# A router and the end of the second attention interleaved anew, in a fused two-layer kernel on one core

## The diff under test

- The shared expert's up weights (ws1, ws3) are issued ahead of the experts' weights, and no longer wait for the last scores. To give them room, the keys and values of the second attention (kb1, va) and the weights behind them lie 2048 elements further on in their buffer.
- The variances of the router's first two groups are taken in the step of tile 11 (of 0 to 15), their reciprocal roots after the denominators of tile 10 and no longer of tile 13, and their eight norms in pairs at the ends of the steps of tiles 12, 13 and 14, the last pair after the residual of tile 14.
- On TensorE the transposes of group 0 stand ahead of the projection of tile 13, those of group 1 ahead of the last projection, in other PSUM banks (4 and 5 where it was 2 and 3). The first up product of the shared expert is split: its first half stands inside the last tile's transposes, its second behind the last projection.
- ScalarE's and VectorE's programs are ordered to match. The amount of computation is the same.

```diff
@@ -54,6 +54,7 @@
 LATE_ROWS = [(2, 0), (2, 1), (3, 0), (3, 1), (2, 2), (3, 2), (2, 3), (3, 3)]
 BLOCKS = [(0, 0), (1, 1), (2, 2), (3, 3), (1, 0), (2, 1), (3, 2), (4, 3)]
 BW = 2 * HD
+KB0 = 2 * (D // P) * F
 
 F32 = mybir.dt.float32
 BF16 = mybir.dt.bfloat16
@@ -244,10 +245,10 @@
             mybir.dt.uint8).rearrange("p (b s) -> p b s", b=B)
         wsum = cut(masks, 1360, [PAIRS]); shift = cut(masks, 1376, [PAIRS])
 
-        kb1 = cut(late, 0, [B, 2, PW])
+        kb1 = cut(late, KB0, [B, 2, PW])
         csum = cut(late, B * 2 * PW, [KD, NG])
-        va = cut(late, B * 2 * HALF, [B, 2 * len(BLOCKS), BW])
-        lw = B * 2 * HALF + B * 2 * len(BLOCKS) * BW
+        va = cut(late, KB0 + B * 2 * PW, [B, 2 * len(BLOCKS), BW])
+        lw = KB0 + B * 2 * PW + B * 2 * len(BLOCKS) * BW
         wq1s = cut(late, lw, [KD, D]); wo1s = cut(late, lw + 512, [KD, D])
         wk1s = cut(late, lw + 1024, [KD, D]); wv1s = cut(late, lw + 1536, [KD, D])
         odd = cut(late, B * 2 * PW + KD * NG, [2])
@@ -407,13 +408,12 @@
 
             sp.wait_ge(q["f_bt"], 4 + len(LATE_ROWS))
             sp.wait_ge(q["ld_va"], 16 * len(list(value_pieces())))
+            sp.dma_start(sw13[:, 0, :, :], ws1.rearrange("(k p) n -> p k n", p=P)).then_inc(q["ld_sh"], 16)
+            sp.dma_start(sw13[:, 1, :, :], ws3.rearrange("(k p) n -> p k n", p=P)).then_inc(q["ld_sh"], 16)
             for e in range(NE):
                 sp.dma_start(w13[:, e, 0, :, :], w1[e].rearrange("(k p) n -> p k n", p=P)).then_inc(q["ld_w13"], 16)
                 sp.dma_start(w13[:, e, 1, :, :], w3[e].rearrange("(k p) n -> p k n", p=P)).then_inc(q["ld_w13"], 16)
 
-            sp.wait_ge(q["a_sc"], 4 * T)
-            sp.dma_start(sw13[:, 0, :, :], ws1.rearrange("(k p) n -> p k n", p=P)).then_inc(q["ld_sh"], 16)
-            sp.dma_start(sw13[:, 1, :, :], ws3.rearrange("(k p) n -> p k n", p=P)).then_inc(q["ld_sh"], 16)
             sp.wait_ge(q["a_pv"], T)
             sp.dma_start(sw2, ws2.rearrange("(f p) d -> p f d", p=P)).then_inc(q["ld_sh2"], 16)
 
@@ -576,8 +576,8 @@
                 denominators(t)
                 if t == 1:
                     update(11, (1,))
-                if t in (4, 8, 13):
-                    reciprocal_roots({4: 7, 8: 8, 13: 9}[t])
+                if t in (4, 8, 10):
+                    reciprocal_roots({4: 7, 8: 8, 10: 9}[t])
             reciprocal_roots(10)
 
             pool.wait_ge(q["r_zero"], 16 * SLOTS)
@@ -1091,8 +1091,6 @@
                 step1(i, 0)
                 step1(i, 1)
             step1(TB - 1, 0)
-            step1(TB - 1, 1, nxt=False)
-
 
             def router_xt(o, bank):
                 pe.wait_ge(q["r_xn"], 4 * o + 4)
@@ -1113,21 +1111,6 @@
                 for j in range(4):
                     last = tr(ps[:, 7, P * j:P * j + P], lgT[:, P * j:P * j + P])
                 last.then_inc(q["r_lgx"], 1)
-
-            trans_p(TB - 1, 1, "a", "_exp", (0,))
-            inverses(TB - 1, 0)
-            pe.wait_ge(q["a_exp"], T + 1)
-            trans_p(TB - 1, 1, "a", "_exp", (1, 2))
-            projection(TB - 1, 3)
-            pv1(TB - 1, 1)
-
-            pe.wait_ge(q["a_sub"], 4 * T)
-            router_xt(0, 0)
-            pe.wait_ge(q["a_pt"], 3 * T)
-            inverses(TB - 1, 1)
-            router_xt(1, 2)
-            projection(TB - 1, 4)
-
 
             def s_up(o, f, parts_of=range(2)):
                 n = 4 * o + f
@@ -1150,11 +1133,32 @@
                     last.then_inc(q["s_y"], 1)
 
 
+            scores1(TB - 1, 1)
+            trans_p(TB - 1, 0, "a", "_exp", (0,))
+            inverses(TB - 1, -1)
+            trans_p(TB - 1, 0, "a", "_exp", (1, 2))
+            pe.wait_ge(q["a_sub"], 4 * T - 2)
+            router_xt(0, 0)
+            projection(TB - 1, 2)
+            pv1(TB - 1, 0)
+            trans_p(TB - 1, 1, "a", "_exp", (0,))
+            inverses(TB - 1, 0)
+            pe.wait_ge(q["a_exp"], T + 1)
+            trans_p(TB - 1, 1, "a", "_exp", (1,))
             pe.wait_ge(q["ld_sh"], 32)
             pe.wait_ge(q["r_ev"], 2)
-            s_up(0, 0)
+            s_up(0, 0, (0,))
+            trans_p(TB - 1, 1, "a", "_exp", (2,))
+            projection(TB - 1, 3)
+            pv1(TB - 1, 1)
+            inverses(TB - 1, 1)
+            pe.wait_ge(q["a_pt"], 3 * T)
+            router_xt(1, 4)
+            projection(TB - 1, 4)
+            s_up(0, 0, (1,))
+            pe.wait_ge(q["a_sub"], 4 * T)
+            s_up(0, 1)
             pe.wait_ge(q["r_ev"], 4)
-            s_up(0, 1)
             pe.wait_ge(q["a_res"], T)
             router_xt(2, 6)
             s_up(0, 2, (0,))
@@ -1484,12 +1488,15 @@
                         last = copy(pt[k % 2][0:LASTK, c0 + 1, :], bank[0:LASTK, P:2 * P])
                     last.then_inc(q[pre + "_pt"], 1)
 
+            def exp_half(i, k, pre, scale, n):
+                t = 2 * i + k
+                act.wait_ge(q[pre + "_sub"], 3 * t + 2 + n if pre == "n" else 4 * t + 2 + 2 * n)
+                part = sc[k % 2][:, HK // 2 * n:HK // 2 * n + HK // 2]
+                nc.scalar.activation(part, part, ACT.Exp, scale=scale).then_inc(q[pre + "_exp"], 1)
+
             def exps_in_halves(i, k, pre, scale):
-                t = 2 * i + k
                 for n in range(2):
-                    act.wait_ge(q[pre + "_sub"], 3 * t + 2 + n if pre == "n" else 4 * t + 2 + 2 * n)
-                    part = sc[k % 2][:, HK // 2 * n:HK // 2 * n + HK // 2]
-                    nc.scalar.activation(part, part, ACT.Exp, scale=scale).then_inc(q[pre + "_exp"], 1)
+                    exp_half(i, k, pre, scale, n)
 
             def exps(i, k, pre, scale):
                 t = 2 * i + k
@@ -1737,23 +1744,26 @@
                 step1(i, 0)
                 step1(i, 1)
             step1(TB - 1, 0, xn1=False)
-            step1(TB - 1, 1, nxt=False, xn1=False)
-            ev_pt(TB - 1, 1, "a", (0,))
-            widen(TB - 1, 0)
-            ev_inverses(TB - 1, 0)
-            ev_pt(TB - 1, 1, "a", (1, 2))
-            widen(TB - 1, 1)
-
 
             def ev_router(o, bank):
                 for m in range(KD):
                     act.wait_ge(q["r_tx"], 2 * o + m + 1)
                     copy(xT[o][:, m, :], ps[:, bank + m, :]).then_inc(q["r_ev"], 1)
 
+            widen(TB - 1, -1)
+            ev_pt(TB - 1, 0, "a", (0,))
+            ev_inverses(TB - 1, -1)
+            ev_pt(TB - 1, 0, "a", (1, 2))
+            exp_half(TB - 1, 1, "a", HD ** -0.5, 0)
             ev_router(0, 0)
+            exp_half(TB - 1, 1, "a", HD ** -0.5, 1)
+            widen(TB - 1, 0)
+            ev_pt(TB - 1, 1, "a", (0,))
+            ev_inverses(TB - 1, 0)
+            ev_pt(TB - 1, 1, "a", (1, 2))
+            widen(TB - 1, 1)
             ev_inverses(TB - 1, 1)
-            ev_router(1, 2)
-
+            ev_router(1, 4)
 
             def s_silu(o, f):
                 n = 4 * o + f
@@ -2295,18 +2305,23 @@
             soft(5, 0, "a", lambda: between(5, -2, 8))
             res1(5, -2)
             recip1(5, -1)
+            variances(9)
             step1(5, 1)
-            for n in range(2 * TB - 4, 2 * TB - 2):
+
+            tiles_of = [[t + j for t in GROUPS[2 * n:2 * n + 2] for j in range(4)] for n in range(2)]
+
+            def routed(a, z):
+                normed(10, tiles_of[0][a:z], lambda t: xn4[:, t, :], "r_xn")
+
+            for n in range(2 * TB - 4, 2 * TB - 1):
                 step1(0, n)
-
-            tiles_of = [[t + j for t in GROUPS[2 * n:2 * n + 2] for j in range(4)] for n in range(2)]
-
-            step1(TB - 1, 0)
-            variances(9)
-            soft(TB - 1, 1, "a", lambda: between(TB - 1, -1), whole=False)
+                routed(2 * (n - 2 * TB + 4), 2 * (n - 2 * TB + 5))
+            soft(TB - 1, 1, "a", lambda: att1(TB - 1, -1), whole=False)
             res1(TB - 1, -1, True)
+            recip1(TB - 1, 0)
+            norm_stats(tile_of(TB - 1, -2))
             norm_stats(tile_of(TB - 1, -1))
-            recip1(TB - 1, 0)
+            att1(TB - 1, 0)
             s3 = sc[1].rearrange("p (h t) -> p h t", h=H)
             dve.wait_ge(q["a_exp"], T)
             dve.wait_ge(q["a_rden"], T - 1)
@@ -2314,10 +2329,9 @@
             dve.wait_ge(q["a_exp"], T + 1)
             v.tensor_reduce(den[:, 8:H], s3[:, 8:H, :], AX.X, ALU.add).then_inc(q["a_den"], 1)
             recip1(TB - 1, 1)
-            att1(TB - 1, 0)
-            normed(10, tiles_of[0], lambda t: xn4[:, t, :], "r_xn")
             res1(TB - 1, 0, last=True)
             norm_stats(tile_of(TB - 1, 0))
+            routed(6, 8)
             att1(TB - 1, 1)
             res1(TB - 1, 1, last=True)
             norm_stats(tile_of(TB - 1, 1))
```

## What the kernel has to compute

```python
x = x + tanh(g_xattn[0]) * L0_xattn(layernorm(x), ctx, ...)
x = x + tanh(g_ffn[0]) * L0_ffn(layernorm(x), ...)
x = x + tanh(g_xattn[1]) * L1_xattn(ctx, layernorm(x), mask, Wq, Wk, Wv, Wo)
x = x + tanh(g_ffn[1]) * L1_ffn(layernorm(x), w_router, w1, w3, w2, ws1, ws3, ws2)

def L1_xattn(src, tgt, mask, Wq, Wk, Wv, Wo):    # 16 heads of 16
    scores = where(mask, q @ k.T / sqrt(HD), -inf)
    return (softmax(scores) @ v) @ Wo.T

def L1_ffn(x, w_router, w1, w3, w2, ws1, ws3, ws2):
    scores = softmax(x @ w_router)
    expert_weights, expert_indices = top_k(scores, 2)
    moe_out = sum over the two experts of weight * (silu(x @ w1[e]) * (x @ w3[e])) @ w2[e]
    shared = (silu(x @ ws1) * (x @ ws3)) @ ws2
    return shared / 3 + moe_out * 2 / 3
```

## The kernel as it stood

| what | value |
|---|---|
| time, median of 3 runs | 675.38 us (674.38 to 677.45) |
| the profiled execution's own time | 679.14 us |
| its span | 677.2 us |
| TensorE (PE) busy | 654.9 us, 97% |
| VectorE (DVE) busy | 387.3 us, 57% |
| ScalarE (ACT) busy | 308.3 us, 46% |
| GpSimd (POOL) busy | 193.3 us, 29% |
| TensorE's share of the chain that ended last | 90% |

### One profiled run, no edit

The page is one execution under the profiler, slowest core; times in us unless marked ns, Lnnn a source line. Parts: engine busy times, 40 slices in busy tenths (PEclk is TensorE's granted clock), DMA queues, the critical chain, the costliest instruction groups (busy, mean ns, idle before and its releaser), DMA issues.

```text
span 677.2 us, 12383 instructions
## 1 busy us (share of the span) xinstructions
PE 654.9 (97%) x4078; PEld 445.2 (66%) x4079; DVE 387.3 (57%) x949; ACT 308.3 (46%) x596; POOL 193.3 (29%) x216
## 2 busy tenths in 40 slices
PE   8999999999999999899999899999999999999993
PEld 8677677677674443488887546657556777777682
DVE  4788877878833643888978558222434444444431
ACT  3454345345355545587887441110433444444520
POOL 3100000000000000598677103661023234333324
PEclk9999999999999999999999799999999999999997
DMA  9772000000007000000392001332644567676643
GB/s 294 208 226 56 0 1 0 0 0 0 0 17 233 0 0 9 2 2 3 108 380 75 31 1 40 130 114 95 194 110 107 122 173 180 178 180 179 155 107 39
DMA packets 54109, 63.50 MB, mean 94 GB/s; under 512 B 11394, under 2 KB 38100, under 8 KB 54066
## 3 DMA queue, kind: packets, MB, share of 16 engines
q1 hardware_dynamic: 46146, 52.68, 24.1%
q0 software_dynamic: 7920, 10.27, 9.1%
HBM read 46.12 MB, written 16.65 MB: 93 GB/s over the span
## 4 chain that ended last, share of the span: by engine, by line
PE 90%; POOL 3%; DVE 3%; issue 2%; ACT 1%; DMA 1%; POOLq 0%; SPq 0%; ACTq 0%; DVEq 0%
PE ps L636 80%; PE ps L639 9%; POOL masks L571 1%; POOL masks L568 1%; DMA early<-in_wk 1%; DVE stats L1915 0%; POOL out_rows L594 0%; ACT work L1421 0%; POOL masks L569 0%; ACT work L1498 0%; DVE x_rows L2202 0%; POOLq L155 0%; POOL rstd L528 0%; DVE maxes L2050 0%; DVE work L2056 0%
## 5 line engine op out<-in xcount | busy, mean ns | idle before, releaser
L636 PE MATMUL ps<-middle,work 128*128 128x256 f32 (+5 forms) x856 | 173.4, 411 | 1.2 <-ACT work L1421 0.8
L636 PEld LDWEIGHTS ps<-middle,work 128*128 128x128 f32 (+1 forms) x856 | 113.0, 163 | 49.2 <-issue 30.2
L1421 ACT ACTIVATE work<-ps 128x512 f32<-128x512 f32 (+1 forms) x202 | 81.5, 442 | 135.8 <-PE ps L639 125.0
L594 POOL DMA_INDIRECT out_rows<-masks x43 | 68.6, 1595 | 144.3 <-DMA out_rows<-masks 57.9
L636 PE MATMUL ps<-work,late 128*32 128x128 f32 (+2 forms) x928 | 100.3, 314 | 0.0
L636 PEld LDWEIGHTS ps<-work,late 128*32 128x32 f32 (+1 forms) x928 | 82.9, 148 | 20.3 <-issue 12.5
L636 PE MATMUL ps<-early,late 128*128 128x512 f32 (+2 forms) x192 | 77.8, 608 | 0.3 <-ACT early L1571 0.3
L636 PE MATMUL ps<-late,work 32*128 32x154 f32 (+2 forms) x528 | 76.2, 397 | 1.6 <-DVE work L2245 1.6
L639 PE MATMUL ps<-consts_sb,work 128*128 128x128 f32 (+1 forms) x520 | 76.1, 275 | 1.7 <-DVE work L1925 1.5
L639 PEld LDWEIGHTS ps<-consts_sb,work 128*128 128x128 f32 (+1 forms) x520 | 60.7, 140 | 17.9 <-issue 11.3
L528 POOL TENSOR_TENSOR rstd<-var_eps,minus_half 128x4 f32<-128x4 f32 (+1 forms) x11 | 14.3, 1304 | 196.0 <-DVE var_eps L1937 195.9
(11 more groups left out here) (256 smaller groups left out, 901.0 us busy)
## 6 DMA issues: line engine op xcount, KB each, us to landing
late<-in_w SPq DMA_DIRECT2D x36, 512.0 KB, 4.4
early<-in_w SPq DMA_DIRECT2D x16, 512.0 KB, 10.5
expert_rows<-work SPq DMA_DIRECT2D x34, 130.0 KB, 3.1
work<-expert_rows SPq DMA_DIRECT2D x34, 130.0 KB, 3.1
middle<-in_w SPq DMA_DIRECT2D x8, 512.0 KB, 8.2
out_rows<-x_rows SPq DMA_DIRECT2D x4, 512.0 KB, 3.0
x_rows<-in_x SPq DMA_DIRECT2D x2, 768.0 KB, 11.1
late<-in_ws SPq DMA_DIRECT2D x3, 512.0 KB, 3.9
```

What stands on the lines that cost most here:

```text
L594: pool.indirect_dma_start(out[:, :], bass.IndirectOffsetOnAxis(ap=index, axis=0), rows, None, compute_op=ALU.add).then_inc(q["e_add"], 16)
L636: return nc.tensor.matmul(o, l, r, start=start, stop=stop, **kw)
L1421: return nc.scalar.activation(o, i, ACT.Copy)
```

## A guess before measuring

TensorE, busy for 97% of the span, was taken as the bound; 3.56 us of waits plus 3.5 us of low clock, at most 7.1 us, less 0.9 us left 6.2 us: 669.2 us, range 667.3 to 672.8 us.

## Measured

The kernel needs nearly the same time, 0.35% less.

| | before | changed |
|---|---|---|
| time, median of 14 executions each | 675.29 us (673.14 to 677.45) | 672.84 us (671.06 to 675.53) |
| ratio | | 0.9965, 95% interval 0.9953 to 0.9978 |
| span of the profiled execution | 677.2 us | 672.2 us |

The kernel is 2.4 us faster, where 6.2 us were forecast (the interval is 1.5 to 3.2 us). The two traces differ by 5.0 us, twice as much as the medians: the trace of before is of an execution of 679.14 us, longer than each of the 14 timed ones, in which TensorE's clock was low in the drain. Why the traces differ by more than the medians is the question of what follows.

The account below looks back on a forecast made before the run.

Parts of the forecast that it names:

- the clock term: Drain of the second attention: granted clocks of 0.70 over 8 us and 0.89 over 10 us cost 3.5 us together.
- The low clock does hang on the waits of the drain: Drain of the second attention: with the gaps filled, TensorE's clock was expected to stay up, worth 3.5 us.
- the term for waits: Drain of the second attention, 364 to 390 us: TensorE's gaps of 0.88, 2.52 and 0.16 us, 3.56 us together.
- the reason given for the long wait: Tile 14: 1.65 us of reciprocal roots ahead of its denominators, on which TensorE's 1.77 us wait for widened inverses hangs.
- The half up product inside the last tile: Last tile's drain: half an up product, 1.76 us of TensorE work that stood behind the drain, helps fill it.
- The term for waits that remain: Norms overrunning VectorE's 0.63 us free per step, and second router groups with 1.76 us less cover: 0.9 us, an estimate.
- The rival named: Last tile's VectorE and ScalarE chain keeps TensorE waiting at lower clock: about 678 us; slower by over 0.5%, chance 0.06.

## Looking back

### Why the prediction was wrong: it took the clock of one traced execution for the kernel's

The forecast was 6.2 us from a sum of 3.56 us of waits and 3.5 us of low clock, less 0.9 us of waits that remain. The measured change is 2.4 us (ratio 0.9965, interval 0.9953 to 0.9978).

- **The main cause of the measured gain is waits of TensorE that were shortened or filled.** At full clock the drain of the second attention, from the last scores to the router's logits, took 27.57 us in the kernel before and 23.90 us in the changed one, 3.67 us less. A new wait of 0.96 us in an earlier step takes some of it back, which leaves 2.7 us, inside the measured interval of 1.5 to 3.2 us.
- **The step that failed is the clock term, 3.5 us counted in full.** The first trace of the kernel before had granted clocks of 0.70 over 8 us and 0.89 over 10 us in the drain. A second trace of the same kernel, with the same waits (1.79 us where it had been 1.77 us), had 1.00 there, and its drain was 2.60 us shorter (27.57 against 30.17 us). Of 63 executions of the kernel before whose mean clock is on record, 26 lay at 0.989 to 0.992 and took 677.5 us in the mean; the other 37 took 674.8 us. So the loss is real, 2.6 us, but comes in some 4 executions of 10: 1.1 us in the mean, where 3.5 us were counted. And in the traced execution too it was 2.60 us and not 3.5: the term took the low clock over whole stretches, although TensorE was idle in parts of them, which the term for waits had counted already, and the slower work left a shorter wait before the last projection (0.16 us against 0.45 us). A mark was there to see: the profiled execution's own time, 679.14 us, stood 3.8 us above the median of 675.38 us. That this is near the clock term is chance: of the 5.8 us by which that trace is longer than the second one, 2.6 us lie behind TensorE's last products.
- **The low clock does hang on the waits of the drain**, as the prediction had it. With products of no use, for which TensorE was busy 2.8 us in all, put into three of those waits and no work moved, the kernel took 0.9979 of its time (0.9963 to 0.9995), although its drain was still 27.57 us, and none of 12 executions had a mean clock at or under 0.992. With only the variances and their roots moved, which leaves 0.17 us less of waits in all, none of 10 had one. The changed kernel had one of 14. The Trainium skill's page "TensorE: Matmul & The Clock Gate", in Part 1, says that how many products run at the lower clock when a kernel starts differs from run to run of the same kernel; no run here shows that of a start. What the runs show is a fall in the middle of a kernel, which came in 26 of 63 executions.
- **In the drain the change did what was forecast, in other sizes.** Against the first trace it is 6.27 us shorter (30.17 to 23.90 us): 3.67 us of waits and 2.60 us of clock. That this is near the 6.2 us of the forecast is chance, as the 0.96 us lost in an earlier step are not in it. The long wait for the inverses of tile 14 is gone; one of 0.39 us, for the last two norms of the router's second group, is left. But the reason given for the long wait, the roots ahead of the denominators, was only a part of it: with the roots and variances alone moved, it fell from 1.79 to 1.05 us. The rest, as that trace shows it, was ScalarE's order, copies ahead of the widening of the inverses, which the change turns round too; that was not tested alone. The half up product inside the last tile is worth 1.17 us: with it put back behind the last projection the drain took 25.07 us.
- **The term for waits that remain was too small, and its reason was another one.** It was put at 0.9 us, for norms that overrun VectorE's free time and for a second pair of router groups with less to hide behind. The first three pairs of norms cost nothing (0.64 or 0.65 us each, in place), and the second pair of groups made no wait. What came was 0.39 us in the drain and 0.96 us in the step of tile 11, from the variances: their last addition, of eight columns, ran beside GpSimd's sum of 1.30 us and took 1.26 us instead of 0.17 us. With the variances taken sooner in that step, so that the addition began 0.30 us before the sum, it took 0.17 us and the wait was gone, though a like one of 1.53 us came two steps later, where a pair of norms now met a sum.
- **The rival named, the last tile's chain making TensorE wait as long as before and at the lower clock, did not come:** in the drain one wait of 0.39 us is left, and the clock there was 1.00.

What stays open: executions without the low clock differ by 2.1 us in the mean (674.8 and 672.7 us), 0.6 us less than the traces give, and their mean clocks are alike (0.996), so the clock does not explain it. With the low clock in one of 14 executions and no longer in 26 of 63, another 0.9 us should have come in the mean; that would make 3.6 us, more than the interval holds. What took the rest no run shows. The trace of the changed kernel lost clock at 280 to 285 us (0.77), behind a wait that both kernels have (1.47 and 1.46 us); of the eight traces it is the only one that did, and how often that happens was not measured.

### What to carry to other kernels

A trace is one execution: hold its own time against the median before anything is summed from it, and count a loss that only the traced execution shows, such as a low clock, by how often it comes. Terms that stand in every execution (waits, durations) can go into the sum in full; the clock term only by its share. Small work moved into an engine's free time is not free if it falls beside another engine's work that holds it up: look at what runs next to its new place, not only at whether the place is long enough.

### What the runs showed of the hardware

- TensorE's clock after the same waits: 1.00 in one execution and 0.70 over 8 us in another, of the same kernel. After waits of 0.71, 1.79 and 0.75 us within some 7 us the engine was still at its upper level, 2.4 GHz, in the one trace; after waits of 0.70, 1.77 and 0.75 us it was at its lower level, 1.2 GHz, in the other, where the granted clock was 0.50 from 375.5 to 382 us and the projection took 2.07 us instead of 1.13 us.
- VectorE beside GpSimd: an addition of 128x8 took 0.17 us alone and 1.26 us when it began 0.06 us after GpSimd's sum of 1.30 us; it ended at 349.53 us, the sum at 349.51 us. Two norms beside another such sum took 2.04 us instead of 0.65 us. Maxima, which read PSUM, took 1.44 us beside such a sum as elsewhere. The Trainium skill's page "SBUF — State Buffer", in "Who interferes with whom", says that VectorE's operations of this kind (`tensor_scalar`) can enter a mode of two ports, that in this mode they contend with GpSimd for a shared pair of ports, and that whichever issues first has the pair for its whole instruction while the other is blocked. The ends, 0.02 us apart, agree.
